# SyncE issues all column transfers, and the first attention layer's product runs as four jobs of 192 columns

### What does this kernel compute?

```python
# network 0: x_norm -> GAT(4 heads of 192) -> GAT(2 heads of 96) -> [x, out2] @ Wu
def gat_conv(x, src, dst, W, a_src, a_dst, bias, H, C, n):
    h = (x @ W).reshape(n, H, C)                      # W: 768 x 768
    s_src = (h * a_src).sum(-1)                       # "dots", one per head
    s_dst = (h * a_dst).sum(-1)
    e = jax.nn.leaky_relu(s_src[src] + s_dst[dst], 0.2)
    emax = jax.ops.segment_max(e, dst, num_segments=n)
    ee = jnp.exp(e - emax[dst])
    denom = jax.ops.segment_sum(ee, dst, num_segments=n)
    alpha = ee / denom[dst]
    out = jax.ops.segment_sum(alpha[:, :, None] * h[src], dst, num_segments=n)
    return out.reshape(n, H * C) + bias
# network 2: GAT(4 heads of 256) -> ln/relu + residual product -> GAT(1 head of 768) -> ...
```

### What does the change do?

Three parts. First, the column writes, the row reads and the writing of `r_rest` leave ACT's program and go to SP, behind the weight loads of the next job, one head at a time. ACT's waits go with them; the end-of-stage waits of ACT move to SP and DVE in the attention stage. Head 0's maxima move from job 1 to job 2 (`first_job`), where there are more than two jobs, so this changes p5 too. Head 1's `r_s_row` and head 0's `r_d_row` are read in the product stage, for both networks. Second, p0 becomes four jobs of 192 columns, one head each, and its rows have `d_row`; g0 has `given=3`. Third, in the attention stage SP issues the first two weight loads ahead of the biases, and DVE waits for `g_f_bias` only at the first `finish`.

```diff
@@ split_products, SP @@
+                def write_columns(j):
+                    sp.wait_ge(wide_made, j)
+                    for h in range(nh * (j - 1), nh * j):
+                        for dst, src in ((rows.s_dram, k.parts[:, 0]), (rows.wide_dram, rows.wide)):
+                            sp.dma_start(scattered(dst[h]), src[:, h], ...).then_inc(rows.cols_written, 16)
+                        if h == 0:
+                            sp.wait_ge(rows.cols_written, 32)
+                            sp.dma_start(rows.s_row[:], rows.s_dram[0].partition_broadcast(P)).then_inc(rows.s_in, 16)
+                            if rows.d_row is not None:
+                                sp.dma_start(rows.d_row[:, 0, 0], rows.wide_dram[0].partition_broadcast(P))...
...
                     if j + 1 < nj:
                         load_w(j + 1, range(RAW if soon else kb))
+                    if rows is not None and j:
+                        write_columns(j)
+                    if rows is not None and j == first_job:        # first_job = min(2, nj - 1)
+                        sp.wait_ge(topped, NT)
+                        sp.wait_ge(rows.cols_written, 32 * nh * (nj - 1) if nj == 2 else 64)
+                        sp.dma_start(rows.s_row[:], rows.s_dram[1].partition_broadcast(P)).then_inc(rows.s_in, 16)
+                        sp.wait_ge(first_rest, 1)
+                        sp.dma_start(scattered(rows.rest_dram[0]), rows.rest[:], ...)
+                        if rows.d_row is not None:
+                            sp.wait_ge(rows.rest_written, 16)
+                            sp.dma_start(rows.d_row[:, 0, 1], rows.rest_dram[0].partition_broadcast(P))...
@@ split_products, ACT @@
-                def transfers(j, t):
...
-                        if rows is not None:
-                            transfers(j, t)
...
-                    act.wait_ge(rows.cols_written, 32 * (nj - 1))
-                    if rows.d_row is not None:
-                        act.wait_ge(rows.d_in, 32)
@@ first_head, DVE @@
-                    if j == 1 and 4 <= t <= 8:
+                    if j == first_job and 4 <= t <= 8:
@@ attention, SP @@
+                if given:
+                    sp.wait_ge(rows.cols_written, 32 * given)
-                if given > 1:
-                    read_s(1)
+                for n in range(RAWS if jobs else 0):
+                    load_w(n)
+                ...                                   # vec, f_bias
+                for n in range(RAWS, kb):
+                    load_w(n)
+                if given:
                     read_wide(1)
                 if left < heads:                      # column writes of the last head
...
                     sp.wait_ge(written, 32)
@@ attention, DVE @@
-                if jobs:
-                    dve.wait_ge(f_bias_in, 16 * len(jobs))
+                    if f == 0:                        # in finish(f)
+                        dve.wait_ge(f_bias_in, 16 * len(jobs))
@@ build @@
-                        rows0 = Rows(nc, k, s4, "r0", 4, d_row=False)
+                        rows0 = Rows(nc, k, s4, "r0", 4)
-                            gat("0", 4, 192, 384, columns(xn_t), ...
+                            gat("0", 4, 192, 192, columns(xn_t), ...
-                        attention(nc, k, "g0", 4, 192, v, k.parts[:, :, 0:4], rows=rows0, given=2)
+                        attention(nc, k, "g0", 4, 192, v, k.parts[:, :, 0:4], rows=rows0, given=3)
```

More of the change, by code:

```diff
@@ L832, in split_products @@
     biased = [j for j in jobs if j.bias is not None]
+    nh = len(jobs[0].dots)
+    first_job = min(2, nj - 1)
     with ExitStack() as ctx:
@@ L1062, in stage_counts @@
                     act.copy(c_st[:, t % 2], src[:, :, t * P:(t + 1) * P]).then_inc(c_staged, 1)
-                def transfers(j, t):
-                    if 0 < j < nj and t == 0:
-                        old = jobs[j - 1]
-                        nh = len(old.dots)
-                        act.wait_ge(wide_made, j)
-                        for dst, src in ((rows.s_dram, k.parts[:, 0]), (rows.wide_dram, rows.wide)):
-                            act.dma_start(dst[nh * (j - 1):nh * j].rearrange("h (t p) -> p h t", p=P),
-                                          src[:, nh * (j - 1):nh * j],
-                                          allow_slow_non_contiguous=True).then_inc(rows.cols_written, 16)
-                    if j == 1 and t == 2:
-                        act.wait_ge(rows.cols_written, 32)
-                        act.dma_start(rows.s_row[:], rows.s_dram[0].partition_broadcast(P)).then_inc(rows.s_in, 16)
-                    if j == 1 and t == 4 and rows.d_row is not None:
-                        act.dma_start(rows.d_row[:, 0, 0], rows.wide_dram[0].partition_broadcast(P)).then_inc(rows.d_in, 16)
-                    if j == 2 and t == 1 or nj == 2 and j == 2:
-                        act.wait_ge(first_rest, 1)
-                        act.dma_start(scattered(rows.rest_dram[0]), rows.rest[:],
-                                      allow_slow_non_contiguous=True).then_inc(rows.rest_written, 16)
-                    if j == 2 and t == 4 and rows.d_row is not None:
-                        act.wait_ge(rows.rest_written, 16)
-                        act.dma_start(rows.d_row[:, 0, 1], rows.rest_dram[0].partition_broadcast(P)).then_inc(rows.d_in, 16)
                 for j, job in enumerate(jobs):
@@ L1102, in _ @@
                             stage_counts(j, t)
-                if rows is not None:
-                    if nj == 2:
-                        transfers(2, 0)
-                    act.wait_ge(rows.cols_written, 32 * (nj - 1))
-                    if rows.d_row is not None:
-                        act.wait_ge(rows.d_in, 32)
             @block.vector
@@ L1189, in first_head @@
                     if 0 < j < nj and t == 0:
-                        nh = len(jobs[j - 1].dots)
                         dve.wait_ge(dotted, 2 * NT * nh * j)
@@ L1489, in _ @@
                     sp.dma_start(d_row[:, 0, 1], rows.rest_dram[0].partition_broadcast(P)).then_inc(rest_in[0], 16)
-                if given > 1:
-                    read_s(1)
+                for n in range(RAWS if jobs else 0):
+                    load_w(n)
+                if vec is not None:
+                    sp.dma_start(vec[:], bias.partition_broadcast(P)).then_inc(vec_in, 16)
+                at = 0
+                for j in jobs:
+                    sp.dma_start(f_bias[:, at:at + j.w.shape[1]], j.bias.partition_broadcast(P)).then_inc(f_bias_in, 16)
+                    at += j.w.shape[1]
+                for n in range(RAWS, kb):
+                    load_w(n)
+                if given:
                     read_wide(1)
@@ L1497, in _ @@
                                      allow_slow_non_contiguous=True).then_inc(written, 16)
-                if vec is not None:
-                    sp.dma_start(vec[:], bias.partition_broadcast(P)).then_inc(vec_in, 16)
-                at = 0
-                for j in jobs:
-                    sp.dma_start(f_bias[:, at:at + j.w.shape[1]], j.bias.partition_broadcast(P)).then_inc(f_bias_in, 16)
-                    at += j.w.shape[1]
-                for n in range(kb if jobs else 0):
-                    load_w(n)
-                if left < heads:
                     sp.wait_ge(written, 32)
-                if given <= 1 and heads > 1:
+                if not given and heads > 1:
                     read_s(1)
@@ L1571, in largest @@
                 def largest(h, t):
-                    if h:
-                        dve.wait_ge(s_in, 16 * h)
+                    if given and h == 1:
+                        dve.wait_ge(rows.s_in, 32)
+                    elif h:
+                        dve.wait_ge(s_in, 16 * (h - 1 if given else h))
                     else:
@@ L1599, in scores @@
                         dve.wait_ge(row_out, 9)
+                    else:
+                        dve.wait_ge(rows.d_in, 32)
                     if m >= NE:
@@ L1694, in _ @@
                 elif not early:
-                    ahead = 4
+                    ahead = 8
                     for t in range(ahead):
```

11 lines of the change are left out of this document (9 added, 2 removed).

### What does the profiler show before the change?

One profiled execution on the slowest core, in us unless ns is written; L12 is line 12 of the kernel. 1 busy time (PEld: TensorE's weight loads), 2 busy tenths in 40 slices (PEclk: granted clock), 3 DMA queues, 4 the chain that ended last, 5 costly groups with the idle time before them and its releaser, 6 DMA issues. The chain is left out here.

```text
span 4133.7 us, 55701 instructions
## 1 busy us (share of the span) xinstructions
PE 3323.6 (80%) x21922; PEld 3174.5 (77%) x21923; DVE 1866.3 (45%) x3441; ACT 1089.2 (26%) x1910; POOL 514.8 (12%) x682
## 2 busy tenths in 40 slices
PE   7915478676998566895679934999999999999898
PEld 7815477575998565885568823999899999999898
DVE  6757586665232565665765664122223221221111
ACT  2303133232343221322332311222323221222212
POOL 0001000010210332110211101111111112120110
PEclk9956798587999688997789976999999999999999
DMA  1221210022111212111100022232333222222312
GB/s 25 50 63 31 31 37 14 15 64 84 45 49 60 77 23 43 49 34 51 58 28 21 26 93 90 61 83 75 87 89 81 69 65 65 72 64 56 98 56 71
DMA packets 279456, 232.87 MB, mean 56 GB/s; under 512 B 108937, under 2 KB 264498, under 8 KB 279165
## 3 DMA queue, kind: packets, MB, share of 16 engines
q1 hardware_dynamic: 150645, 160.77, 13.8%
q10 hardware_dynamic: 128520, 68.19, 6.4%
HBM read 194.98 MB, written 33.94 MB: 55 GB/s over the span
## 5 line engine op out<-in xcount | busy, mean ns | idle before, releaser
L2412 PE MATMUL psum<-p_w_hi,h_lo 128*125 128x384 f32 (+1 forms) x1680 | 532.9, 317 | 45.4 <-POOL p_w_lo L2181 30.5
L1806 PE MATMUL psum<-v,g_e 125*125 125x193 f32 (+4 forms) x2320 | 425.2, 342 | 145.8 <-DVE g_e L1611 145.8
L2413 PE MATMUL psum<-p_w_lo,h_hi 128*125 128x384 f32 (+1 forms) x1680 | 531.0, 316 | 0.0
L2415 PE MATMUL psum<-p_w_hi,h_hi 128*125 128x384 f32 (+1 forms) x1680 | 530.1, 316 | 0.0
L2473 PE MATMUL psum<-p_c_st,p_v_lo 125*128 125x312 f32 (+1 forms) x1800 | 510.7, 309 | 16.8 <-ACT p_c_st L2240 16.8
L1806 PEld LDWEIGHTS psum<-v,g_e 125*125 125x125 f32 x2320 | 383.8, 201 | 178.5 <-issue 87.9
L2473 PE MATMUL psum<-p_c_st,p_v_hi 125*128 125x312 f32 (+1 forms) x1800 | 508.7, 308 | 0.0
L2240 ACT CAST p_c_st<-p_c 125x624 fp32r<-125x624 uint16 (+2 forms) x450 | 285.7, 679 | 394.7 <-DMA p_c<-c_dram 212.0
L2322 DVE TENSOR_TENSOR p_v_lo<-psum,p_v_hi 125x384 fp32r<-125x384 f32 (+1 forms) x210 | 108.9, 519 | 547.0 <-ACT p_v_hi L2256 547.0
L2412 PEld LDWEIGHTS psum<-p_w_hi,h_lo 128*125 128x125 f32 x1680 | 315.9, 188 | 51.0 <-POOL p_w_lo L2181 28.1
L2473 PEld LDWEIGHTS psum<-p_c_st,p_v_lo 125*128 125x128 f32 x1800 | 338.1, 191 | 18.9 <-ACT p_c_st L2240 18.9
(11 more groups left out here) (253 smaller groups left out, 6205.8 us busy)
## 6 DMA issues: line engine op xcount, KB each, us to landing
p_c<-c_dram ACTq DMA_DIRECT2D x45, 761.7 KB
p_w_raw<-in_L_gnn_w_rel_dram SPq DMA_DIRECT2D x96, 192.0 KB
p_c<-c_dram ACTq DMA_DIRECT2D x30, 610.4 KB
p_c<-c_dram ACTq DMA_DIRECT2D x15, 766.6 KB
p_w_raw<-in_L_gnn_W_dram SPq DMA_DIRECT2D x84, 128.0 KB
c_dram<-counts SPq DMA_DIRECT2D x15, 610.4 KB
res_dram<-g_fin SPq DMA_DIRECT2D x70, 125.0 KB
p_scale<-inv_dram SPq DMA_DIRECT2D x54, 156.0 KB, 3.1
```

The costliest lines, as they stand in the source:

```text
L1806: ins = pe.matmul(ps[0:P, bank, off:off + c1 - c0], w[:, t * P:(t + 1) * P], v[:, b, h, c + c0:c + c1], start=first, stop=(b == NT - 1), s ...
L2412: pe.matmul(prod, lo[:, b, cols], w_hi[:, slot, :w], start=(b == 0), stop=False)
L2413: pe.matmul(prod, hi[:, b, cols], w_lo[:, slot, :w], start=False, stop=False)
L2415: ins = pe.matmul(prod, hi[:, b, cols], w_hi[:, slot, :w], start=False, stop=end)
```

### What were the times without the change?

| | us |
|---|---|
| median of 3 runs | 4136.69 (4130.13 to 4139.37) |
| the profiled execution | 4135.6, its span 4133.7 |
| stage p0, first PE instruction to the last small operation of DVE | 369.5 to 468.8 |
| stage g0, up to the end of its sums | 470.2 to 683 |
| stage p1 (192 columns, depth 8 x 96) | 698 to 757 |
| stage p5 | 1377 to 1545 |
| stage g2 | 1545 to 1905 |
| stage g3 begins | 2116 |

### What happened to the run time?

The edit saved 1.3% of the run time.

| | time, us | ratio to the kernel before |
| --- | --- | --- |
| before | 4137.2 median of 4 runs | 1 |
| changed | 4082.8 median of 4 runs (4069.6 to 4092.9) | 0.987, 95% interval 0.9837 to 0.9902 |
| changed, profiled execution | 4069.6, span 4067.8 | |

The changed kernel is faster by 54 us; 41 were forecast. Its profiled execution is the fastest of its runs, 13 us under their median, so its span is 66 us under the one of the kernel before (4067.8 against 4133.7), not 54.

What follows compares the result with a forecast made beforehand. Bounded by waits, not PE: the tile loop, ACT's column writes, g0's row reads, g2's biases; DVE within g0. 4136.7 with +32.7 -19.5 -22 -28.5 -4 (sum -41.3) gives 4095 us; own range 4080 to 4112, overall 4080 to 4140.

Steps and rivals of the forecast that it cites:

- The clock in p0: p0's 192-column matmuls on 128 rows get PE's high clock: 118 ns each, 2.1 us for a tile of 18.
- Part 1: p0: cutting the product into four jobs of 192 columns costs +32.7 us, ends -8 and +70.
- The terms for the boundary and the maxima: p0: two job boundaries at 3.8 us more each, 7.6; the job with the maxima 11.6 more, 3 for low clock.
- Part 2: g0: first rows already there, first scores 25.9 us sooner, 6.4 lost to maxima; net -19.5 us, ends -26 to -10.
- The maxima between the scores: g0: head 1's four maxima, formerly done in the waiting time, now stand between scores where DVE is the bound: +6.4 us.
- Part 3: p5: ACT without transfers, maxima moved to job 2: -22 us, ends -8 and -30.
- The 3 us for a start at the low clock: p5, job 3: starts at the low clock after the maxima of job 2, +3 us.
- the stall that I had at 2 us: p5, job 3: loses a stall of 2 us.
- Part 4: g2 and g3: the bias wait goes, -28.5 us in g2 (ends -29 and 0), -4 in g3 (-6 to 0).
- L: Rival, chance 0.27: p0 at the low clock throughout, costing +69.8 us; total 4133 us, no change.
- N: Rival, chance 0.10: g2's gain of 28.5 us comes back as another wait; total 4124 us.
- S: Rival, chance 0.05: all transfers in SP's one queue make it the bound, 104 us late in all; total 4199 us.

Runs made afterwards that it cites:

- e8: Changed kernel with p1's 192-column product on 128 rows instead of 96, the added 32 per block being zeros: 4069.8 us, ratio 0.9815.
- e2: Kernel before plus only fill biases and weights issued ahead of the last head's column writes, DVE's bias wait at the first finish: 4116.0 us, ratio 0.9922.
- e3: Kernel before with only p5's transfers moved from ACT to SP, the maxima staying in job 1: 4133.2 us, ratio 0.996.
- e6: Changed kernel with fill biases and weights issued behind the column writes again, DVE's bias wait left late: 4103.7 us, ratio 0.9892.
- e7: Changed kernel with DVE's bias wait back ahead of the first scores, the changed issue order kept: 4103.5 us, ratio 0.9904.
- e4: Changed kernel with head 0's maxima back in job 1 in both networks: 4117.4 us, ratio 0.9926.
- e1: Changed kernel with p0 again in two jobs of 384 columns, transfers still on SP: 4078.7 us, ratio 0.9827.
- e5: e1 with SP issuing later column writes and the next row read only after head 0's rest row landed, six maxima ahead: 4078.0 us, ratio 0.9827.
- e9a: e1 with two row reads at g0's start issued by ACT instead of SP, five maxima ahead of the scores: 4077.3 us, ratio 0.9847.

### Why was the prediction right, step by step?

*The sign and the size.* 4095 forecast, 4082.8 measured. All four parts had the sign that they were given, and the mechanism too, but for g3, where it is open. By the steps of the table most of the error lies in two terms, parts 1 and 3. Two of the signs that the prediction named for itself were missed on the good side: p0 ended at 492.3 and not near 501, with tiles 2.2 us apart instead of 2.3 to 2.5, and p5 was to be 145 to 148 us long, which is the window of 168 us less 22; the same window is 139 us now.

*The clock in p0, the step on which the result hung.* Right: 0.82 on average, six matmuls in 0.82 to 0.90 us, 1.00 from 475 to 490. The argument that 128 rows would do what p1's 96 didn't was only a choice then; e8 shows it.

*Part 1, mis-sized: +32.7 forecast, +23.3 and +26.8 measured.* The job lengths of the first profile say where. Job 0 ends at 405.4 instead of 409.5 by my sum, jobs 1, 2 and 3 take 25.6, 36.5 and 24.8 us, where my terms gave 27.8, 35.6 and 28.5; together 9.1 us less. The loop takes 2.2 a tile and not 2.4, which over the 32 tiles without maxima between them is 6.4 of the 9.1. The third tile began where I had it (383.10 against 383.5). The terms for the boundary and the maxima were good: from job 2's fifth tile to job 3's first it is 25.8 us, forecast 26.

*Part 2.* -25.9 forecast, -26.7 measured. The maxima between the scores cost 3.0 and 5.7, not 6.4. With e2 and e3 as further profiles of the old g0, and e6, e7 and e8 of the new one, it is 3 us on the mean: DVE is the bound in g0, but not all the time.

*Part 3, mis-sized: -22 forecast, -26.9 and -25.3 measured.* Job 1 was forecast at 27.8 and took 28.2, job 2 at 40.7 and took 42.2. The difference is job 3, forecast 1 us longer and in fact 4.5 shorter in the first profile (25.6 against 30.1; 27.0 in the second). Both of its terms were off. The 3 us for a start at the low clock were nothing new: from the job's first matmul to its second tile it was 3.7 us before and is 3.6 now. And the stall that I had at 2 us cost more. The rows of ACT, DVE and PE in job 3 of the kernel before, behind the two column writes that ACT issued at 1520.71 and 1521.00:

```profile
1522.57 0.37 ACT L1051 COPY v<-psum 125x256 f32<-125x256 f32 x1 [3.46 <-issue]
1522.97 0.42 DVE L1155 CUSTOM_DVE_ANT_0 p_prod_row<-v,p_vecs 125x256 bf16<-125x256 f32 x1 [2.29 <-ACT v L1051]
1524.76 1.64 PE L1264 MATMUL psum<-p_w_hi,p_l_lo 128*125 128x256 f32 x6 [2.15 <-DVE p_l_lo L1121]
```

PE stood still for 2.15 us, and its clock fell: these six matmuls take 1.64 us instead of 0.98 in the tile ahead of them. From the job's first matmul to its fifth tile it was 14.4 us, and is 10.6 now.

e3 and e4 divide the gain into 15 for the queue and 10 to 12 for the maxima. My working gave the second no price of its own: "neither stalls nor maxima" hid that early maxima also wait for their row.

*Part 4.* -28.5 and -4 forecast, -28.4 and -4.6 measured, and -32 alone in e2. In g3 the size is right, and the reason stays open. POOL began 7.3 us earlier in the stage, but e6 has it begin at 9.1 us as late as before (9.6) and is 4 us shorter than before all the same; and DVE's wait for `g_vec` is 3.61 us in the first profile and 0.37 in the second, with g3 equally long to 0.3 us. What I had not seen is that either half of the edit would have brought most of it (e6, e7).

*The rivals.* L: out by the clock. N: out by e2 for g2, and in g3 a wait of 3.6 us for `g_vec` was seen in one profile, without a longer stage. S: SP issued the weights of job 3 in p0 at 424.18, POOL had split them by 445.5, and PE needed them at 467.5.

*What the forecast didn't ask.* It summed network 0 to +13 and called the whole a gain. The four jobs cost 23 to 27 us and gave 27 back, and e1 shows that the same kernel without them is faster still, by some 12 us.

### What carries over to other kernels?

A step that lengthens one stage to fill a wait in the next is worth only what the wait was, less what was already done in it; sum the two stages together before judging the edit, and try it without.
A wait for data that is needed late should stand at the first use, and what is needed first should be issued first. Here each of the two alone gave some 20 us in g2, and only both gave all 26.
Before a stage is called PE-bound, look at its granted clock: p1 was full at 0.50, and at 1.00 its tile took 2.85 us instead of 5.04.

### What did the runs show of the hardware?

Filling 32 unused rows with zeros raised the granted clock of a 192-column product from 0.50 to 1.00 and cut its tile from 5.04 to 2.85 us, at the price of one 8.43 us memset by POOL in the stage before, which lay beside other work.
A column of 1250 single elements and its row read back is a slow path. The write takes 6.1 us with nothing before it in the queue (in g0 of the changed kernel, 523.98 to 530.10), 11.0 with a row read issued 1 us ahead, and 13.7 beside row reads of another queue; a row read of 625 KB is some 5 us at the 107 to 124 GB/s of the windows (worked out); from its issue to the scores that need it, it took 7.7 us, and 12.9 with another row before it. Neither reordering (e5) nor a second issuing engine (e9a) brought g0's start forward by more than 2.4 us.
POOL's cast of 128x256 takes 1.62 us while DVE works on 125x1250 elements beside it, and 0.40 us while DVE stands still.
Open: why executions of the changed kernel spread over 0.57% (4069.6 to 4092.9). The two profiles differ by 3.5 us in p0, 1.6 in p5, 5 in g2 and 4 behind g3, 2.6 in g0 and 3.5 between g1 and p5, with no single place.
